# Batch columns read from the table of all batches, ones written as f32 words, and a new order on every engine of a two-layer graph attention kernel

### What is the reference?

```python
h = relu(layernorm(x))
x = x + relu((adj @ h) @ K0) * (any(h != 0) per row)
h = relu(layernorm(x))
q, k, v = split_heads(h @ W_qkv)                  # 8 heads of 64, interleaved per head
attn = 0.33 * softmax(mask(q @ k.T / 8))          # mask: both nodes valid
attn = attn + 0.33 * masked(adj) + 0.33 * exp(-masked_dist(adj))
x = x + (attn @ v) @ W_out + b_out
```

### What does the change do?

It has five parts. (1) The copy `take_par` and its buffer `par` and semaphore are gone; the readers take `par_all[:, f]` directly. (2) Two fills with ones write float32 words that hold two float16 ones. (3) `eps` is an immediate of the addition. (4) The lists of all engines are reordered in `first`, `body` and `final`. (5) In the lists some casts and subtractions have changed their engine: in `body` the casts `p_high` (0, 1), (5, 1) and (6, 1) go from VectorE to ScalarE, and the subtraction `p_low` (1, 1) from POOL to VectorE.

```diff
+TWO_ONES = struct.unpack("f", struct.pack("2e", 1.0, 1.0))[0]
-        par = sb("par", [P, 2, 2, NT], F32)
 # SyncE, first():
+                load_x(0)
                 load_adj(0)
-                load_x(0)
+                load_k0()
+                load_ident()
+                load_mask_rows()
+                load_out()
                 load_qkv()
-                load_out()
-                load_ident()
                 load_b()
-                load_mask_rows()
-                load_k0()
                 store_mask_bias()
...
+                load_adj(1)
+                load_x(1)
                 move_high(0, 0)
-                load_x(1)
-                move_bias(0, 1)
-                load_adj(1)
 # ScalarE: adj_exponential and body()
-                    act.wait_ge(par_ready, f + 1)
+                    if f == 0:
+                        act.wait_ge(columns_ready, 1)
...
-                                     bias=par[:, p, 1, jt:jt + 1]).then_inc(adj_exp, 1)
+                                     bias=par_all[:, f, 1, jt:jt + 1]).then_inc(adj_exp, 1)
...
+                adj_high(f, 0)
+                adj_exponential(f, 0)
                 if before:
                     hi_pair_out(b - 1, PAIRS - 1)
                 exponentials(b, 0, 0)
                 exponentials(b, 0, 1)
-                adj_high(f, 0)
+                p_high(b, 0, 0)
+                adj_exponential(f, 1)
                 relu_norm(f, q, 0, 0)
+                p_high(b, 0, 1)
                 adj_high(f, 1)
-                p_high(b, 0, 0)
+                hi_u(b, 0)
+                adj_exponential(f, 2)
                 relu_norm(f, q, 0, 1)
...
 # VectorE: helpers, first() and body()
-                nc.vector.memset(var_eps[:], EPS)
...
-                nc.vector.tensor_tensor(var_eps[:], meanvar[:, :, 1], var_eps[:], ALU.add).then_inc(ln_var, 1)
+                nc.vector.tensor_scalar(var_eps[:], meanvar[:, :, 1], EPS, None, ALU.add).then_inc(ln_var, 1)
...
-            def take_par(f, p):
-
-                wait(dve, o_free, O_USES * (f - 1))
-                if f == 0:
-                    dve.wait_ge(columns_ready, 1)
-                nc.vector.tensor_copy(par[:, p].rearrange("p a t -> p (a t)"),
-                                      par_all[:, f].rearrange("p a t -> p (a t)")).then_inc(par_ready, 1)
...
-                nc.vector.memset(qb[DH:DH + 1], 1.0).then_inc(ones_ready, 1)
+                nc.vector.memset(qb[DH:DH + 1].bitcast(F32), TWO_ONES).then_inc(ones_ready, 1)
...
                 norm_stats(0, 0, 0, 1)
+                norm_var(0, 0)
+                norm_bias(0, 0)
                 cast_mask()
                 adj_low(0, 0)
-                norm_var(0, 0)
-                norm_bias(0, 0)
                 adj_low(0, 1)
+                h_high(0, 0)
                 spread_mask()
-                take_par(0, 0)
...
                 take_maxima(b, 1, 0)
-                p_high(b, 0, 1)
                 norm_bias(f, 0)
+                adj_parts(f, 0)
+                adj_parts(f, 1)
                 if before:
                     add_projection(b - 1, q, 0)
...
                 lo_u(b, 1)
+                divide(b, 0)
                 p_low(b, 1, 0)
-                adj_parts(f, q, 0)
-                adj_parts(f, q, 1)
+                p_low(b, 1, 1)
...
                 mask_keys(f, q)
-                p_high(b, 5, 1)
-                adj_parts(f, q, 3)
+                adj_parts(f, 2)
                 lo_pair(f, 0, Q)
...
-                p_high(b, 6, 1)
...
 # POOL
-                nc.gpsimd.memset(km[DH:DH + 2], 1.0).then_inc(ones_placed, 1)
+                nc.gpsimd.memset(km[DH:DH + 2].bitcast(F32), TWO_ONES).then_inc(ones_placed, 1)
...
             def body(b, p):
                 f, q = b + 1, 1 - p
+                adj_low(f, 0)
                 norm_rstd(f, 0)
                 p_low(b, 0, 1)
-                adj_low(f, 0)
                 adj_low(f, 1)
                 h_low(f, 0)
-                p_low(b, 1, 1)
                 p_low(b, 3, 1)
                 norm_rstd(f, 1)
                 p_low(b, 5, 0)
                 p_low(b, 5, 1)
-                add_b(f, q)
+                p_low(b, 6, 0)
+                h_low(f, 1)
+                g_low(f, 0)
                 p_low(b, 6, 1)
                 p_low(b, 7, 1)
-                p_low(b, 6, 0)
-                h_low(f, 1)
                 p_low(b, 7, 0)
-                g_low(f, 0)
                 g_low(f, 1)
+                add_b(f, q)
```

More of the change, by code:

```diff
@@ L24 @@
+import struct
 from contextlib import ExitStack
@@ L438, in body @@
                 move_maxima(b, p, 1)
+                if load:
+                    load_adj(b + 2)
                 move_bias(b + 1, 0)
-                move_bias(b + 1, 1)
                 move_high(b + 1, 0)
                 if load:
-                    load_adj(b + 2)
                     load_x(b + 2)
                 move_low(b + 1, 0)
+                move_bias(b + 1, 1)
                 move_maxima(b + 1, 1 - p, 0)
-                move_high(b + 1, 1)
                 if load:
                     move_mask_bias(b + 2, p)
+                move_high(b + 1, 1)
                 move_low(b + 1, 1)
             def final(b, p):
+                store(b - 1, 1 - p)
                 move_maxima(b, p, 1)
-                store(b - 1, 1 - p)
                 store_half(b, p, 0)
@@ L685, in first @@
                 turn_mask()
-                sum_batches()
+                adj_h1(0, 0)
+                adj_h1(0, 1)
                 sum_nodes()
                 turn_wv()
-                adj_h1(0, 0)
-                adj_h1(0, 1)
                 t_kernel(0, 0)
+                sum_batches()
                 t_kernel(0, 1)
-                product_wc()
                 h2_transposes(0, 0)
@@ L698, in first @@
                 key_mean(0)
+                product_wc()
                 queries_keys(0, 0, Q)
                 queries_keys(0, 0, K)
+                queries_keys(0, 1, Q)
                 maxima_steps(0, 0, 0, 0)
-                queries_keys(0, 1, Q)
                 queries_keys(0, 1, K)
+                values(0, 0)
                 maxima_steps(0, 0, 0, 1)
-                values(0, 0)
                 values(0, 1)
@@ L745, in body @@
                 scores(b, p, 2, 0)
+                maxima_transpose(b, 1)
                 scores(b, p, 2, 1)
@@ L801, in final @@
                 attend(b - 1, q, HEADS - 1, 0)
+                scores(b, p, 0, 0)
+                scores(b, p, 0, 1)
                 attend(b - 1, q, HEADS - 1, 1)
[L803 to L806, removed]
                 scores(b, p, 1, 0)
                 scores(b, p, 1, 1)
+                pair_transposes(b - 1, PAIRS - 1)
+                u_product(b, 0)
+                maxima_steps(b, p, 1, 0)
                 projection(b - 1, 0)
-                maxima_steps(b, p, 1, 0)
+                maxima_steps(b, p, 1, 1)
                 projection(b - 1, 1)
-                maxima_steps(b, p, 1, 1)
+                maxima_steps(b, p, 1, 2)
                 projection(b - 1, 2)
-                maxima_steps(b, p, 1, 2)
+                maxima_steps(b, p, 1, 3)
                 projection(b - 1, 3)
-                maxima_steps(b, p, 1, 3)
+                scores(b, p, 2, 0)
+                scores(b, p, 2, 1)
+                maxima_transpose(b, 1)
                 attend(b, p, 0, 0)
-                scores(b, p, 2, 0)
                 attend(b, p, 0, 1)
-                maxima_transpose(b, 1)
-                scores(b, p, 2, 1)
                 scores(b, p, 3, 0)
+                scores(b, p, 3, 1)
                 attend(b, p, 1, 0)
-                scores(b, p, 3, 1)
                 attend(b, p, 1, 1)
@@ L1017, in first @@
                 relu_norm(0, 0, 0, 1)
+                gather_wv()
                 high_qkv(Q)
-                gather_wv()
+                high_kernel()
+                adj_exponential(0, 0)
                 high_qkv(K)
-                high_kernel()
-                adj_exponential(0, 0, 0)
                 hi_t(0, 0)
-                adj_exponential(0, 0, 1)
+                hi_t(0, 1)
+                relu_y(0, 0)
+                relu_y(0, 1)
+                copy_wvT()
                 high_qkv(V)
[L1026 to L1031, removed]
+                adj_exponential(0, 1)
                 relu_norm(0, 0, 1, 0)
@@ L1035, in first @@
                 hi_h2T(0, 1)
+                adj_exponential(0, 2)
                 hi_pair(0, 0, Q)
+                adj_exponential(0, 3)
                 hi_pair(0, 0, K)
+                mean_scaled(0)
+                g_high(0, 0)
                 hi_pair(0, 1, Q)
@@ L1069, in body @@
                 exponentials(b, 1, 1)
+                hi_u(b, 1)
+                p_high(b, 1, 1)
                 p_high(b, 1, 0)
[L1071 to L1074, removed]
+                negate_maxima(b, 1)
                 exponentials(b, 2, 0)
                 exponentials(b, 2, 1)
```

(154 more changed lines are left out.)

74 lines of the change are left out of this document (33 added, 41 removed).

### What did one profiled run look like?

One profiled execution on the slowest core, in us unless ns is written; L12 is line 12 of the kernel. 1 busy time (PEld: TensorE's weight loads), 2 busy tenths in 40 slices (PEclk: granted clock), 3 DMA queues, 4 the chain that ended last, 5 costly groups with the idle time before them and its releaser, 6 DMA issues.

```text
span 1246.4 us, 29032 instructions
## 1 busy us (share of the span) xinstructions
PE 1160.9 (93%) x11708; PEld 689.2 (55%) x11708; DVE 1077.0 (86%) x1811; ACT 823.2 (66%) x1260; POOL 575.3 (46%) x287
## 2 busy tenths in 40 slices
PE   3779999999999999999999999999999999999998
PEld 1326565556655556555565555555565555655565
DVE  4768899888989989899898989989899898989975
ACT  3439577585866859567685866848576685956754
POOL 2132646436263553636446263553636346363631
PEclk9879999999999999999999999999999999999999
DMA  3150514306042240604315051240704325060220
GB/s 133 39 124 2 136 40 103 73 3 157 19 117 58 61 115 2 157 19 103 73 25 134 19 131 44 65 112 2 157 19 103 73 43 133 2 152 23 53 69 18
DMA packets 85892, 90.70 MB, mean 73 GB/s; under 512 B 8576, under 2 KB 77312, under 8 KB 85760
## 3 DMA queue, kind: packets, MB, share of 16 engines
q1 hardware_dynamic: 85760, 88.86, 29.7%
HBM read 29.96 MB, written 8.40 MB: 31 GB/s over the span
## 4 chain that ended last, share of the span: by engine, by line
PE 67%; DVE 15%; ACT 9%; issue 6%; DMA 2%; SPq 1%; POOL 0%; ACTq 0%; DVEq 0%; POOLq 0%
PE f_ps L468 29%; PE o_ps L468 10%; PE s_ps L592 5%; PE s_ps L594 5%; ACT p_f L953 4%; PE s_ps L570 4%; PE o_ps L613 4%; PE o_ps L617 3%; DVE p_s L1295 3%; PE o_ps L615 3%; DVE maxima L1289 3%; ACT h_f L870 2%; PE m_ps L627 2%; DVE f_ps L1266 1%; DVE p_s L1299 1%
## 5 line engine op out<-in xcount | busy, mean ns | idle before, releaser
L1652 POOL TENSOR_TENSOR p_s<-p_f,p_s 128x1024 f16<-128x1024 f32 x140 | 304.9, 2187 | 437.7 <-DVE p_s L1295 219.7
L1289 DVE TENSOR_REDUCE maxima<-s_ps 128x2 f32<-128x1024 f32 x256 | 307.1, 1217 | 43.7 <-PE s_ps L570 43.7
L953 ACT ACTIVATE p_f<-s_ps 128x1024 f32<-128x1024 f32 x256 | 254.7, 1019 | 17.6 <-PE s_ps L594 17.6
L592 PE MATMUL s_ps<-qa,ka 128*128 128x512 f16 x512 | 195.5, 382 | 22.2 <-DVE maxima L1289 12.3
L613 PE MATMUL o_ps<-vh,p_s 128*128 128x65 f16 x2048 | 204.3, 194 | 1.0 <-DVE o_pair L1318 0.6
L617 PE MATMUL o_ps<-vh,p_s 128*128 128x65 f16 x2048 | 204.2, 193 | 0.0
L615 PE MATMUL o_ps<-vl,p_s 128*128 128x64 f16 x2048 | 204.0, 192 | 0.0
L613 PEld LDWEIGHTS o_ps<-vh,p_s 128*128 128x128 f16 x2048 | 186.8, 97 | 21.3 <-issue 5.4
L594 PE MATMUL s_ps<-qb,km 66*128 66x512 f16 x512 | 195.5, 382 | 0.0
L615 PEld LDWEIGHTS o_ps<-vl,p_s 128*128 128x128 f16 x2048 | 185.9, 98 | 15.4
L468 PE MATMUL f_ps<-hT,wqkv 128*128 128x512 f16 x768 | 186.5, 383 | 4.1 <-issue 3.0
(11 more groups left out here) (106 smaller groups left out, 1905.9 us busy)
## 6 DMA issues: line engine op xcount, KB each, us to landing
adj_sb<-in_adj SPq DMA_DIRECT2D x16, 1024.0 KB, 6.5
qa<-slab SPq DMA_DIRECT2D x128, 128.0 KB
ka<-slab SPq DMA_DIRECT2D x128, 128.0 KB
xin<-in_x SPq DMA_DIRECT2D x16, 512.0 KB, 8.8
km<-slab SPq DMA_DIRECT2D x64, 128.0 KB
qb<-slab SPq DMA_DIRECT2D x64, 128.0 KB
out<-x SPq DMA_DIRECT2D x15, 512.0 KB, 2.9
mask_all<-mask_bias_rows SPq DMA_DIRECT2D x16, 128.0 KB, 3.5
```

The lines of the kernel that those rows point to most:

```text
L592: nc.tensor.matmul(s_ps[:, half, k, :], ka[:, h, cols], qa[:, h, :], start=True, stop=False)
L953: nc.scalar.activation(p_f[:, h % 2, half, :].rearrange("p (k n) -> p k n", k=2), s_ps[:, half], ACT.Exp, scale=DH ** -0.5).then_inc(s_fre ...
L1289: nc.vector.reduce_max(maxima[:, h:h + 2, it], s_ps[:, j % 2], AX_X).then_inc(s_free[j % 2], 1)
L1652: nc.gpsimd.tensor_tensor(p_s[:, h % 2, half, LO, :], p_f[:, h % 2, half, :], p_s[:, h % 2, half, HI, :], ALU.subtract).then_inc(p_lo[half ...
```

### How long did it take before?

| | before |
|---|---|
| median of 3 executions | 1245.96 us (1245.68 to 1249.6) |
| profiled execution: time, span | 1248.2 us, 1246.4 us |
| granted clock of TensorE, mean | 0.986 |
| TensorE matmuls busy | 1160.9 us, 93% |
| VectorE busy | 1077.0 us, 86% |
| ScalarE busy | 823.2 us, 66% |
| POOL busy | 575.3 us, 46% |
| share of the chain that ended last | PE 67%, DVE 15%, ACT 9%, issue 6%, DMA 2% |

### What did the forecast say?

The prediction took TensorE to bound the kernel. From 1246 us it subtracted 11 us for the middle batches and 8 us for the start, with zero for the last batch, giving 1227 us, range 1210 to 1248.

### Faster or slower?

New time over old: 0.954, so faster.

| | before | after |
|---|---|---|
| median | 1247.05 us (4 executions) | 1188.26 us (4 executions, 1187.16 to 1188.77) |
| ratio | | 0.954, interval 0.951 to 0.958 |
| span of the profiled execution | 1246.4 us | 1186.0 us |
| granted clock of TensorE, mean | 0.986 | 0.996 |
| TensorE idle in the span | 85.5 us | 36.4 us |

The kernel is faster by 4.6%, 58.8 us, where 19 us were forecast. Of the 60.4 us between the two profiled spans 49.1 are idle time of TensorE and 11.3 are shorter matmul time (1160.9 against 1149.6 us busy), with a mean granted clock of 0.996 where it was 0.986.

The account below looks back on a forecast made before the run.

Parts of the forecast that it names:

- TensorE bounds the kernel, and no order can win more than its idle time, 42 us between 120 and 1160: Middle stretch, 120 to 1160 us: TensorE idles 4.0%, so reordering the same matmuls can save at most 42 us there.
- A quarter of these 42 us will be won: Batches in the middle: earlier releases and better placed columns of adj work win about a quarter of TensorE's idle time, 11 us.
- Three casts moved to ScalarE relieve VectorE: Each batch: three 1022 ns casts leave VectorE; with the copy gone and one subtraction added, it sheds 2.9 us.
- The start wins 8 us: Start of the kernel: x loaded first and norm_var moved ahead win 8 us, after later waits may eat some.
- The first link: Start: the chain rstd, relu, h high, h low begins 5 to 8 us earlier and takes the first product with it.
- The last batch wins nothing: End of the kernel: the last batch was put at zero gain.
- POOL's new order may stall VectorE at norm_rstd, at 2 us a batch: Batches: two more POOL operations before rstd stall VectorE and TensorE; 15 batches lose 30 us, giving 1257 us; no separate chance.

### Why the prediction had the right direction and a third of the size

The forecast was 1227 us (1210 to 1248) for a change that took the kernel from 1247.05 to 1188.26 us.

**The main cause.** Two operations of VectorE, a copy of eight columns and one cast, stood ahead of what TensorE waits for and were held until an operation of POOL had ended. The cast takes 0.69 us beside an idle POOL and took 2.82 beside `add_b`, in every batch; the copy took 2.1 us in 7 of 16 places and 0.16 in the others, and which it is turns on who comes first, since in 14 of them a subtraction of POOL starts within 0.03 us of it. The change takes the copy away, puts the cast on ScalarE and puts `add_b` at the end of POOL's list; TensorE's waits behind the two, 24.0 and 12.3 us, went with them. With the copy taken away alone the kernel took 1230.45 us, with POOL's `add_b` moved to the end of its list as well 1209.88 us, with the cast left on VectorE, and with the new start on top 1191.72 us. A batch went from 74.02 over 73.05 and 71.6 to 71.3 us in the whole change. The start is the other cause, with 18.4 us of the 60.4 between the two profiled spans.

**TensorE bounds the kernel, and no order can win more than its idle time, 42 us between 120 and 1160.** It held here: 37.9 us came from the 14 batches there. But a lower granted clock lengthens the matmuls too, and idle time does not count that: one operation of VectorE 0.5 us longer, in the kernel without the copy, added 18.6 us to TensorE's busy time and 8.6 to its idle time.

**A quarter of these 42 us will be won.** This step failed, and most of the error lies in it: 11 us were put there and 37.9 came. The quarter was not worked out from rows. The rows that would have given it were there: the cast's mean of 1022 ns, half as long again as the 687 ns of VectorE's cast of the same size for `h_s` in the same trace, and a copy of eight columns at 1018 ns. Both were read as costs of work, to be multiplied and taken off (2.9 us a batch in all), although the same copy took 0.17 us at the start. The minimum, median and maximum of the group (0.682, 0.686 and 2.899 us) would have shown that one place in each batch is held, and the chain of waits names that place: a cast of 2.74 us, the slab, then TensorE. The price is the wait of TensorE behind it, 24.0 us in all, plus 12.3 us behind the maxima that come after the held copy: about 36 us, against the 37.9 that came.

**Three casts moved to ScalarE relieve VectorE.** The relief as such brought little: with all casts left on VectorE, the copy gone, `add_b` moved and the new start, the kernel came within 3.5 us of the changed one. But one of the three is the held cast, so the change takes its hold away twice; what its move to ScalarE alone would have brought was not tried. In the changed kernel VectorE is even held longer elsewhere: `rows_used` takes 1.98 us in 14 batches where it took 0.16, and nobody waits for it. A third operation on the chain of before, the predicated copy into f_ps (mean 1.62 us), was held too. It fell to 0.85 us in the changed kernel and stayed at 1.64 in the one that came within 3.5 us of it, so it is worth no more than these.

**The start wins 8 us.** The first link was right, and slightly too small: 5 to 8 us were forecast for the first product, and it starts 8.75 us earlier, at 14.95 and not 23.70. The step that took this for all of it failed: batch 1 starts 18.4 us earlier. The first scores start 15.2 us earlier, 6.4 more than the first product; in the new list the loads of batch 1 are no longer issued between the moves to `ka` and those to `qb`. These are the first scores of before (two TensorE rows of its timeline) and of after:

```profile
75.28 0.59 PE L592 MATMUL s_ps<-qa,ka 128*128 128x512 f16 x1 [6.08 <-DMA qb<-slab]
76.08 0.63 PE L592 MATMUL s_ps<-qa,ka 128*128 128x512 f16 x1
```

```profile
60.11 0.38 PE L593 MATMUL s_ps<-qa,ka 128*128 128x512 f16 x1
```

The wait of 6.08 us for the move to `qb` is gone, and so is the lower clock after it: a matmul took 0.63 us after the wait and 0.38 in the changed kernel. That the order of these loads alone did this was not tried; with the lists of the start alone changed, batch 1 began 19.7 us earlier and the kernel took 1234.77 us. The copy was then held in 12 places and not 7, so part of the gain was lost behind it. Added last, with the copy gone, the start gave 18.2 us (1209.88 to 1191.72).

**The last batch wins nothing.** This term was put at nothing without a reason. The stretch from the first adj product of batch 15 on, which holds the end of the last `body` too, became 4.1 us shorter. With the copy gone and `add_b` moved, and the last batch's lists untouched, 3.6 of these came already.

**POOL's new order may stall VectorE at norm_rstd, at 2 us a batch.** It hardly did. VectorE waited 8.1 us in all for rstd, in 17 places, 1.2 us at most, and TensorE did not wait behind it.

### What carries over to other kernels?

Before pricing an operation of VectorE by its mean, look at its minimum and maximum: two values, the long one where POOL works at the same time, mean a hold. What cured it here was to move POOL's call away, or to take VectorE's away; the same cast in another form was held all the same (3.33 us). A hold costs only where something on the bounding engine's path stands behind it: `rows_used`, held for 1.8 us a batch in the changed kernel, cost nothing that the waits show. Where two calls of the engines start within 0.03 us of each other, as the copy and a subtraction of POOL did, any other change can shift who is held, and an experiment on one part can gain or lose some us by that alone. And an opportunity priced by "a fraction of the idle time" should be priced wait by wait.

### What did the runs show of the hardware?

- A held operation of VectorE ends after the operation of POOL that was at work: 0.69 us became 2.82 for a cast, 0.16 became 2.1 for a copy of eight columns, and 0.16 became 1.98 for a tensor_scalar of four columns. A tensor_tensor with both inputs in SBUF took 3.33, where a subtraction of that size takes 1.22. Operations with an input in PSUM kept their time (slab 0.69 us, maxima 1.22 us). The predicated copy into f_ps was held too (0.69 us alone, up to 2.48).
- The hold works the other way as well. In the kernel before, where a tensor_tensor of VectorE with two SBUF inputs (`x<-xin,h_f`, 0.68 us) had started first, POOL's subtraction took 2.5 to 2.7 us instead of 2.13, and the VectorE operation kept its time.
- With the copy gone, and the held cast in a form 0.5 us longer, the kernel went from 1230.45 to 1253.9 us. Of the 27.2 us between the two profiled spans 18.6 are longer matmul time. The granted clock was 0.97 to 0.98 in the middle of the run, with stops of TensorE of up to 2.2 us, and 1.00 with stops of up to 1.7. That the stop brings the fall is not shown: with the same longer form and the copy kept, stops just as long left it at 0.99 to 1.00.
- By the profile's rows, a fill of one row with 4096 float16 ones took 3.47 us on VectorE, and with the same bytes as 2048 float32 words 1.76 us.
